# Attention's folded keys split in two, plain parts moved into another tile, and one routed expert taken ahead of its gate

### What does this kernel compute?

```python
# decayed attention, 16 heads of 8 channels
scores = jnp.einsum('bqhd,bkhd->bhqk', q, k) * scale
lag = jnp.abs(idx[:, None] - idx[None, :]).astype(jnp.float32)
attn = jax.nn.softmax(scores * jnp.exp(-alpha * lag), axis=-1)
...
# routed projections, 8 experts; rw is the gate's weight of each token and expert
rw = _gating(n1.reshape(b * t, c), smha_sim, smha_gates, MIN_ATT).reshape(b, t, -1)
q = jnp.einsum('btc,ech,bte->bth', n1, q_proj, rw)
k = jnp.einsum('btc,ech,bte->bth', n1, k_proj, rw)
v = jnp.einsum('btc,ech,bte->bth', n1, v_proj, rw)
```

### What was edited?

Four things are done.

- The folded keys are stored and loaded as two tensors: keys that lie after the queries (`after_folded`) with the queries, keys that lie before them (`before_folded`) later. For group 0 the loads of both come ahead of the other pairs' stores. VectorE's order follows, and it takes one of GpSimd's three third-part subtractions.
- The plain parts live in the tile of the feed-forward weights, whose load is issued after group 1's loads instead of at the start; the third plain part is stored in the attention's block.
- The modulations' rest, the gates and the similarity norms are computed at the end of the attention or in the block after it.
- Expert 0's projections are made from the unscaled tokens while the gate is computed, saved, and later multiplied by the gate's weight and added; 14 scaled steps remain. The weights' low parts move there from GpSimd to VectorE.

```diff
 # load_and_constants
-            sp.dma_start(m.ffn[:, :], m.ffn_in).then_inc(m.ffn_loaded, 16)
 # attention_tiles
-    t.plain = ar[:, at:at + NPART * T].bitcast(BF16).rearrange("p (i a t) -> p i a t", i=2, a=NPART)
+    t.plain = m.ffn[:, 0:NPART * T].bitcast(BF16).rearrange("p (i a t) -> p i a t", i=2, a=NPART)
 # head_projections, ScalarE and SyncE
-                if s == 0:
-                    mod.roots_on_scalar(act)
-                    nc.scalar.preload_act_table(ACT.Exp)
-                    nc.scalar.activation(t.factors, t.factors, ACT.Exp, scale=m.small[:, 0:1])
+            nc.scalar.preload_act_table(ACT.Exp)
+            nc.scalar.activation(t.factors, t.factors, ACT.Exp, scale=m.small[:, 0:1])
...
-            for a, made in enumerate((s_first, s_second, s_third)):
+            for a, made in enumerate((s_first, s_second)):
 # decayed_attention, SyncE
+            store_plain(m, sp, t, NPART - 1, slice(0, 2), m.part_stored[NPART - 1])
...
-            for a, made in enumerate((z.third1, z.third2, z.third3)):
-                for x, ready in ((0, 1), (1, 3)):
-                    sp.wait_ge(made, ready)
+            made = (z.third1, z.third2, z.third3)
+            for a in range(NPART):
+                for x in range(2):
+                    sp.wait_ge(made[a], x + 1 if a < NPART - 1 else 2)
                     store_folded(m, sp, t, x, a, slice(0, 2))
             sp.wait_ge(m.folded_stored, FOLDED_STORED)
-            sp.wait_ge(m.rest_stored, NPART * PART_STORED)
             load_folded(m, sp, t, 0, 0)
             for a in range(NPART):
-                for x in range(2):
+                sp.wait_ge(made[a], 3)
+                store_folded(m, sp, t, 2, a, slice(0, 2))
+            sp.wait_ge(m.before_stored, BEFORE_STORED)
+            for e in range(2):
+                load_before(m, sp, t, 0, e)
+            for e in range(2):
+                sp.wait_ge(m.folded_loaded[e], FOLDED_LOADED)
+            for a in range(NPART):
+                for x in range(3):
                     store_folded(m, sp, t, x, a, slice(2, NH // 2))
...
+                if g == 1:
+                    sp.dma_start(m.ffn[:, :], m.ffn_in).then_inc(m.ffn_loaded, 16)
 # decayed_attention, GpSimd
-            for x in range(3):
+            for x in (0, 2):
                 pool.wait_ge(z.third2, x + 1)
                 nc.gpsimd.tensor_tensor(t.parts[:, 2, x], t.prod[:, x], t.parts[:, 1, x], ALU.subtract).then_inc(z.third3, 1)
 # decayed_attention, TensorE (across)
+                    if c % 4 == 1:
+                        for e in range(2):
+                            pe.wait_ge(m.before_loaded[e], BEFORE_LOADED * (g + 1))
 # decayed_attention, VectorE: order ahead of the scan
-            mod.rest_on_vector(dve)
+            mod.take_on_vector(dve)
             (folds of the queries and of the later keys)
+            rest(0)
+            rest(1)
             (fold of the earlier keys)
-            for x in range(3): (first rests)
-            (gates)
+            dve.wait_ge(z.third2, 2)
+            nc.vector.tensor_tensor(t.parts[:, 2, 1], t.prod[:, 1], t.parts[:, 1, 1], ALU.subtract).then_inc(z.third3, 1)
+            rest(2)
             (the scan)
+            mod.rest_on_vector(dve)
+            (gates)
 # decayed_attention, ScalarE
-            for a in range(NPART):
+            for a in range(NPART - 1):
                 store_plain(m, nc.scalar, t, a, slice(2, NH // 2), m.rest_stored)
             act.wait_ge(m.folded_stored, FOLDED_STORED)
-            act.wait_ge(m.rest_stored, NPART * PART_STORED)
             load_folded(m, nc.scalar, t, 0, 1)
+            store_plain(m, nc.scalar, t, NPART - 1, slice(2, NH // 2), m.rest_stored)
 # routed_projections, TensorE
             gating.start_on_tensor(pe)
+            for s in range(NSUP):
+                pe.wait_ge(z.first_ready, s + 1)
+                for i, name in enumerate(FIRSTS):
+                    three_passes(m, whole[3 * s + i], *m.f_parts(name, 0), sup(n_high, s), sup(n_low, s), True,
+                                 True).then_inc(z.summed, 1)
             gating.finish_on_tensor(pe)
 # routed_projections, ScalarE
             gating.start_on_scalar(act)
+            for j in range(3 * NSUP):
+                act.wait_ge(z.summed, j + 1)
+                nc.scalar.activation(first[:, j, :], whole[j], ACT.Copy).then_inc(z.first_saved, 1)
             gating.finish_on_scalar(act)
```

More of the change, by code:

```diff
@@ L724, in store_folded @@
     rows = slice(2 * HD * pairs.start, 2 * HD * pairs.stop)
[L725 to L729, removed]
+    to, stored = ((m.q_folded, m.folded_stored), (m.after_folded, m.folded_stored), (m.before_folded, m.before_stored))[x]
+    queue.dma_start(to[pairs, :, a].rearrange("x d q t -> (x d) q t"), t.parts[rows, a, x]).then_inc(stored, 16)
 PART_STORED = 16 * 3
@@ L1120, in _ @@
             put_lines(NCH - 1)
+            mod.rest_on_vector(dve)
+            dve.wait_ge(z.constants, GATES)
+            gates = m.rowg[:, 0:2 * E]
+            m.dve.on(dve)(nc.vector.tensor_scalar(gates, gates, 1.0, None, ALU.add))
+            nc.vector.reciprocal(gates, gates)
         @block.scalar
@@ L1257, in _ @@
                 norm.on_vector(dve)
+            mod.sims_on_vector(dve)
         @block.scalar
@@ L1542, in routed_projections @@
     nc = m.nc
-    names = ("spread", "scaled", "high", "low", "used", "q_done", "k_done", "q_free", "k_free", "v_saved", "v_turned",
-             "v_free", "w_high")
+    names = ("first_ready", "summed", "first_saved", "spread", "scaled", "high", "low", "used", "added", "v_saved", "v_turned",
+             "w_high")
     z = semaphores(m.sem, "rp_", names)
-    ROUND_AT = {4 + 3 * i: name for i, name in enumerate(SECOND_SPLIT)}
+    assert NSUP == 2
+    ROUND_AT = {1 + 3 * i: name for i, name in enumerate(SECOND_SPLIT)}
+    LOW_AT = {2: (0, 0), 3: (0, 1), 5: (1, 0), 7: (1, 1)}
+    WEIGH_AT = (1, 4, 6)
     xe, high, low = (v[:, 0:XB * SUP].rearrange("p (u c) -> p u c", u=XB) for v in (tmp, x_high, x_low))
@@ L1552, in routed_projections, with spread_for @@
     sup = lambda tile, s: tile[:, s * SUP:(s + 1) * SUP]
-    STEPS = NSUP * E
+    FIRSTS = ("vp", "qp", "kp")
+    whole = [m.bank[2][:, 0:SUP], m.bank[2][:, SUP:2 * SUP], m.bank[3][:, 0:SUP], m.bank[3][:, SUP:2 * SUP],
+             m.bank[1][:, SUP:2 * SUP], m.bank[0][:, SUP:2 * SUP]]
+    first = m.raw.rearrange("p n q -> p (n q)")[:, 0:2 * 3 * SUP].rearrange("p (j c) -> p j c", j=2 * 3)
+    n_high, n_low = x_high[:, 0:N], x_low[:, 0:N]
+    first_weight = lambda s: acc(0, 1 - s)
+    PER = E - 1
+    STEPS = NSUP * PER
+    FIRST_AT, SECOND_AT = 2, PER + 2
+    spread_at = lambda r: r + 1 + (r >= FIRST_AT) + (r >= SECOND_AT + 3)
+    first_spread_at = lambda s: (FIRST_AT + 1, SECOND_AT + 5)[s]
+    sums_at = lambda s, i: 3 * NSUP + 3 * s + i + 1
     with nc.Block() as block:
-        @block.gpsimd
-        def _(pool):
-            low_weights(m, pool, SECOND_SPLIT, z.w_high)
         @block.tensor
         def _(pe):
[L1561 to L1566, removed]
+            def spread_for(r):
+                if r % PER == 0:
+                    wait_weights(m, pe, gating.gt, r // PER)
+                if r >= 2:
+                    pe.wait_ge(z.scaled, r - 1)
+                spread(m, wB[r % 2], r % PER + 1, r // PER).then_inc(z.spread, 1)
             def turn_v(s):
@@ L1574, in _ @@
             gating.start_on_tensor(pe)
+            for s in range(NSUP):
[3 more added lines that the diff above has]
+                                 True).then_inc(z.summed, 1)
             gating.finish_on_tensor(pe)
             spread_for(0)
+            pe.wait_ge(z.first_saved, 3 * NSUP)
             spread_for(1)
[L1578 to L1595, removed]
+            spread(m, first_weight(0), 0, 0).then_inc(z.spread, 1)
+            for r in range(STEPS):
+                s, e = r // PER, r % PER + 1
+                if r == PER:
+                    pe.wait_ge(z.added, 1)
+                pe.wait_ge(z.low, r + 1)
+                if r + 2 < STEPS:
+                    spread_for(r + 2)
+                if r == SECOND_AT:
+                    pe.wait_ge(z.added, 2)
+                    spread(m, first_weight(1), 0, 1).then_inc(z.spread, 1)
+                x = (high[:, r % XB, :], low[:, r % XB, :])
+                for i, name in enumerate(FIRSTS):
+                    mm = three_passes(m, acc((2, 0, 1)[i], s), *m.f_parts(name, e), *x, e == 1, e == E - 1)
+                    if e == E - 1:
+                        mm.then_inc(z.summed, 1)
+                    elif i == 2:
+                        mm.then_inc(z.used, 1)
+                if s and e == 3:
                     turn_v(s - 1)
@@ L1621, in _ @@
                                             ALU.subtract).then_inc(z.low, 1)
-                if s and s < NSUP and e == 2:
-                    copy_out(s - 1)
-                if s and s < NSUP and e == 5:
-                    copy_v(s - 1)
```

(36 more changed lines are left out.)

148 lines of the change are left out of this document (78 added, 70 removed).

### What does the profiler show before the change?

One profiled execution on the slowest core, in us unless ns is written; L12 is line 12 of the kernel. 1 busy time (PEld: TensorE's weight loads), 2 busy tenths in 40 slices (PEclk: granted clock), 3 DMA queues, 4 the chain that ended last, 5 costly groups with the idle time before them and its releaser, 6 DMA issues. The chain is left out here.

```text
span 608.3 us, 9066 instructions; the slowest of 8 cores (606.4 to 608.3 us)
## 1 busy us (share of the span) xinstructions
PE 467.9 (77%) x2952; PEld 229.7 (38%) x2952; DVE 416.9 (69%) x866; ACT 363.2 (60%) x630; POOL 259.1 (43%) x456
## 2 busy tenths in 40 slices
PE   2903499999999999854599899679866267776797
PEld 2600233434434434331356573245431111112586
DVE  3489489889889886154565454655678899995432
ACT  3652278888888888845233361266466677783642
POOL 4249569878778678420030000003301378784200
PEclk9855689999999999987599999979967555555799
DMA  8245834551330000000000000000071000000000
GB/s 270 80 112 150 246 109 105 153 120 39 107 82 1 3 2 1 3 0 1 0 1 0 1 2 0 1 1 0 0 263 55 0 0 1 1 0 0 2 0 10
DMA packets 7583, 29.21 MB, mean 48 GB/s; under 512 B 2160, under 2 KB 3056, under 8 KB 6768
## 3 DMA queue, kind: packets, MB, share of 16 engines
q1 hardware_dynamic: 5996, 26.04, 15.0%
q10 hardware_dynamic: 1156, 2.07, 1.2%
q0 software_dynamic: 384, 0.53, 0.4%
HBM read 23.38 MB, written 5.24 MB: 47 GB/s over the span
## 5 line engine op out<-in xcount | busy, mean ns | idle before, releaser
L1129 ACT ACTIVATE attention_arena<-bank 128x512 f32<-128x512 f32 x256 | 140.8, 596 | 49.2 <-PE bank L991 32.8
L1115 DVE CUSTOM_DVE_ANT_0 attention_arena<-bank,attention_arena 128x1024 f32<-128x1024 f32 x128 | 150.0, 1222 | 13.3 <-PE bank L978 12.7
L904 POOL TENSOR_TENSOR attention_arena<-attention_arena 128x256 f32<-128x256 f32 x128 | 76.8, 613 | 32.7 <-DVE attention_arena L1115 31.4
L1054 PE MATMUL bank<-attention_arena 128*32 128x256 f32 x1024 | 82.6, 395 | 0.4 <-ACT attention_arena L1129 0.2
L978 PE MATMUL bank<-attention_arena 64*128 64x512 bf16 x256 | 52.5, 408 | 25.5 <-DMA attention_arena<-k_parts 14.1
L1856 POOL TENSOR_TENSOR scaled_low<-ffn_tile,scaled_high 128x512 fp32r<-128x512 f32 x8 | 10.3, 1292 | 109.1 <-ACT scaled_high L1917 109.1
L2313 POOL TENSOR_TENSOR mixer_arena<-mixer_arena 128x1024 f32<-128x1024 f32 x16 | 37.6, 2347 | 21.5 <-ACT mixer_arena L2256 21.5
L1024 PE MATMUL bank<-attention_arena 51*128 51x256 bf16 x384 | 38.3, 278 | 10.6 <-DMA attention_arena<-k_folded 7.3
L2267 ACT ACTIVATE bank<-mixer_arena 128x1024 f32<-128x1024 f32 x32 | 35.7, 1115 | 8.7 <-DVE mixer_arena L2297 8.7
L991 PE MATMUL bank<-ident,attention_arena 128*128 128x128 f32 x256 | 39.5, 289 | 0.0
L2229 PE MATMUL bank<-mixer_arena,ident 128*128 128x512 f32 x32 | 33.2, 1140 | 7.7 <-POOL mixer_arena L2322 7.7
(11 more groups left out here) (371 smaller groups left out, 1003.2 us busy)
## 6 DMA issues: line engine op xcount, KB each, us to landing
late<-exp_w SPq DMA_DIRECT2D x1, 4694.5 KB, 18.1
ffn_tile<-ffn_w SPq DMA_DIRECT2D x1, 3072.0 KB, 18.0
attention_arena<-q_parts SPq DMA_DIRECT2D x32, 96.0 KB
attention_arena<-k_folded SPq DMA_DIRECT2D x7, 288.0 KB
k_folded<-attention_arena SPq DMA_DIRECT2D x3, 576.0 KB, 9.9
attention_arena<-k_folded SPq DMA_DIRECT2D x7, 192.0 KB
attention_arena<-k_parts SPq DMA_DIRECT2D x24, 48.0 KB
att_tile<-att_w SPq DMA_DIRECT2D x1, 1037.0 KB, 7.8
```

The source lines that it names most:

```text
L904: nc.gpsimd.tensor_tensor(own(k), own(k), t.rowmax[:, k % 32:k % 32 + 1].broadcast_to([P, 2 * P]), ALU.subtract).then_inc(z.lowered, 1)
L1054: mm = nc.tensor.matmul(pv[32 * h:32 * (h + 1), :], t.vstat[g % 2][:, j, h, :], t.probsT[:, b % PROBS, h // 2, h % 2, :], start=(s == 0), ...
L1115: nc.vector.tensor_tensor_reduce(weighted(k), score[k % 2][:, :], t.decay[:, start:start + T], 1.0, NEG, ALU.mult, ALU.max, t.rowmax[:, k ...
L1129: nc.scalar.activation(t.probsT[:, b % PROBS, e].rearrange("p q t -> p (q t)"), tiles[tile_of(b, e) % 3], ACT.Exp).then_inc(z.emptied, 1)
```

### How long did it take before?

| | |
|---|---|
| time, median of 3 runs | 611.03 us (610.5 to 611.49) |
| the profiled execution's own time | 610.09 us |
| its span on the slowest core | 608.3 us |
| TensorE busy | 467.9 us, 77% |
| VectorE busy | 416.9 us, 69% |
| ScalarE busy | 363.2 us, 60% |
| GpSimd busy | 259.1 us, 43% |
| GpSimd's three subtractions for the folds' third parts (line 900) | 10.23 us from 45.90 us |
| the 3072 KB of feed-forward weights, issue to landing | 18.0 us from 2.12 us |

### What happened to the run time?

New time over old: 0.9622, so faster.

The kernel after took 588.86 us (median of 4 runs, 586.8 to 599.73) against 611.06 us before; the ratio is 0.9622, with a 95% interval from 0.9606 to 0.9637. That is 23.1 us saved (611.06 x 0.0378), between 22.2 and 24.1. The forecast was 17.5.

The account below looks back on a forecast made before the run. The prediction took TensorE's first product with folded keys, waiting for a transfer, to set the end at the attention's start. Attention 11.5 us plus routed projections 6 made 17.5 us saved, so 593.5 us, range 588 to 601.

Parts of the forecast that it names:

- The wait for folded keys goes: Start of the attention: TensorE's 7.30 us wait before its first product with folded keys goes, as their transfers land near 57 us.
- The scan begins 3 to 6 us earlier: Start of the attention: VectorE's scan of the scores, begun at 50.65 us before, comes 3 to 6 us earlier, 4.5 likely.
- the third part's store: Block before the attention: it ended with the issue of these stores; moving them starts its successor some 3 us earlier.
- the gates' step: Ahead of the scan: this step of 2.90 us leaves VectorE, as do the modulations.
- what the forecast feared: Ahead of the scan: VectorE's one added subtraction, about 1.7 us, may be held up by GpSimd.
- From the scan's start on the chain is the same: Attention from the scan on: chain unchanged, so about 11.5 us are saved and everything behind shifts.
- The routed projections give a net 6 us: Routed projections: fewer scaled steps and a faster first step, less a possible ScalarE delay, save 6 us net.
- Two steps of 2.58 us less: Routed projections: 14 scaled steps remain of 16, at 2.58 us each in full clock, saving 5.2 us.
- The first step at full clock: Routed projections: unscaled products fill TensorE's idle time, so the first scaled step falls from 4.49 to near 2.6 us, saving 1.9.
- The delay of 1 us by ScalarE's copies: Routed projections: ScalarE's six copies may delay the weights by 1 us.
- The way to the other side: Attention's next groups: later bulk stores and 3072 KB of weights delay keys, TensorE waits longer; about 615 us; slower 0.04.

### Why the prediction missed

The kernel takes 587.96 us by the ratio (611.06 x 0.9622), just under the forecast range of 588 to 601; 23.1 us are saved and not 17.5. The main cause of the measured outcome is twofold. The attention's new order (an earlier scan, and no wait for folded keys) is worth about 13.6 us in the trace of core 2; with the old order of the folded keys' transfers put back alone, the kernel took 9.4 us longer, 7.4 of them by the attention's end on that core. The new routed projections are worth about 10 us: alone in the kernel before they saved 9.5 us, and taking them out of the kernel after cost 11.2. They had been forecast at 6, and that is the larger part of the miss.

- **The wait for folded keys goes (forecast 7.30 us).** Right: the first product with folded keys waits for nothing on core 2 of the kernel after. With the old order of these transfers in the new kernel it waited again, 3.1 us, and came 5.3 us later.
- **The scan begins 3 to 6 us earlier, 4.5 likely.** Right in size: 4.6 us (50.6 to 46.0), but the parts are not those of the forecast, so the match is in part luck. The block ahead ended 4.3 us earlier, where the forecast had some 3 from the third part's store that leaves it. That store did end the block in the kernel before (issued until 34.47 us, the block's end at 35.1); but putting it back alone in the new kernel moved the scan by nothing (45.85 against 46.05 us over the cores), since TensorE's value products then held the block's end. Putting ScalarE's two table loads and exponentials back between the second parts made the scan 2 us later. And the gates' step, counted as 2.90 us that leave VectorE, was mostly a wait for GpSimd (0.18 us where it now stands); the wait fell on VectorE's last subtraction instead, about 2.75 us, near what the forecast feared. From the block's start to the scan only 0.3 us were gained.
- **From the scan's start on the chain is the same.** Not quite. The first product with folded keys is 11.3 us earlier (forecast 11.5, though its two terms, 7.30 and 4.5, add up to 11.8), but the attention's end 13.9. Without 7.3 us of idle time in front of them the first three units ran at full clock, 3.53 us instead of 5.66. This term was left out; the attention behind that product is 2.6 us shorter, of which 2.1 lie in these units.
- **The routed projections give a net 6 us. This is the step that failed**, in size and in its terms: 7.7 us in their stretch, 2.4 behind it. Two steps of 2.58 us less gave 5.2, as forecast. The first step at full clock (1.9 us) did not come: it took 4.68 us, and filling the idle time ahead of it with more products only moved the fall of the clock into the step (3.70 us, with 3.00 for the next). The delay of 1 us by ScalarE's copies did not come either; the first scaled step starts 0.4 us sooner after the gate. What the sum left out: two steps of the kernel before took 3.30 us instead of 2.58, since GpSimd's two subtractions for the weights' low parts ran in them and one of VectorE's took 2.21 us instead of 0.69 (1.4 us together; both long steps are back when the old projections are put into the new kernel); the end, from the last step to the causal attention, shrank by 1.0 us, since the values are now summed first, so that they are ready to be turned when the last product ends, where TensorE waited 0.69 us before; and the code behind, unchanged, takes 262.1 us instead of 264.5.
- **The 2.4 us behind the causal attention** show in part in TensorE's granted clock: 0.58 in four microseconds of the second gate before, 1.00 at the same place with the new projections alone. Why the clock stays up there with the new projections is not settled: nothing was run that changes the clock at that place by itself. With the old projections no core gained it; with the new ones most cores did, but not all.
- **The way to the other side** (later bulk stores and the weights' load keep the next groups' keys back until TensorE waits longer than it saved) came in small, and not on every core. On core 2 no wait for a later group's keys is to be seen, and from the first product with folded keys on the attention took 176.4 us instead of 179.0. On cores 1, 3 and 7 of the kernel after TensorE waited 2.3 to 2.5 us for the second group's plain keys, where no core of the kernel before waits. With the third part's store put back, four cores waited 2.1 to 3.6 us, and those were 4 to 6 us slower through the attention than the core that did not wait. As the slowest core sets the time, this costs part of the saving; how much was not tried. The margin shrank because TensorE's products came 11.3 us earlier and the loads of these keys only 6.8 (issued from 73.45 us instead of 80.21, core 2): they still stand behind the bulk stores, for whose landing SyncE waited 3.2 us on core 3. The 3072 KB of weights had no part in it, as their load was issued only at 102.81 us there.

### What carries over to other kernels?

Where an engine waits for a transfer, first ask what that transfer carries beyond what the next step needs, and what else is moving beside it: splitting it and putting the bulk behind was worth 7 to 9 us here. Then ask what the bulk, now later, keeps back: the next group's keys landed with no time to spare, and late on some cores, so one core's trace is not enough. A wait that goes takes its lower clock with it, so the units behind it are to be priced at the clock that they will have. An operation that takes long beside GpSimd may be a wait and not work; moving it away only moves the wait. And when work is moved from one engine to another, look in the rows for the steps of other engines that it had lengthened: two steps of 3.30 us among steps of 2.58 said what the subtractions on GpSimd cost.

### What did the runs show of the hardware?

- TensorE's clock fell in the middle of a step: products of 0.39 us became 0.63 us at 284.25 us, although TensorE had been busy from 271.7 to 279.6 us with hardly a gap; between 279.6 and 282.9 it had done only 1.2 us of work. Putting more products ahead of that idle time did not keep the clock up.
- The unchanged code behind the causal attention took 263.9 to 264.7 us on all eight cores of the kernel before and 264.1 to 264.6 on all eight with the old projections in the new kernel. With the new projections it took 261.9 to 262.7 us on most cores and 264.2 to 264.8 on others, of one and the same execution (a few took 267.8 us or more). In the kernel after, the cores with about 262 us had a granted clock of 1.00 in the four microseconds of the second gate, and cores 1 and 3, with 264.7 us, had 0.65 and 0.64; in the kernel before, three cores had 1.00 there and took about 264 us all the same.
- A small VectorE operation (128x16) took 2.90 us while GpSimd's subtraction ran, and 0.18 us elsewhere. A VectorE subtraction of 1.71 us took 4.46 beside GpSimd's of 3.32.
- Switching ScalarE's table cost 1.28 us and no more: the work ahead of it ended at 23.71 us, the load ran from 23.73, and the next activation started at 25.02. The Trainium skill (ScalarE: Activation LUTs, "What ACT_TABLE_LOAD costs") puts the load at about 1283 ns, as here, and adds a drain of about 1380 ns to every switch; that is not to be seen at this place, and the measurement decides.
- The start of the attention's block differed from core to core by up to 4.1 us in one execution (27.9 to 32.0 us). TensorE's 16 value products ahead of it account for 1.7 us of that: they took 2.03 us at full clock (0.28 us each) on two cores and 3.76 at half clock (0.42 us each) on most others. The rest was there before they started (24.3 to 27.2 us).
